# The normalised x of cross attention: turned on TensorE, or loaded features first and normalised there

**Profile.** How to read it: one execution, slowest core, us unless ns; L and a number is a source line. 1 busy time by engine, 2 the same in 40 slices (tenths; PEclk the granted TensorE clock), 3 DMA queues, 4 the chain that set the end, 5 groups by cost and what they waited for, 6 DMA issues and landing times.

```text
span 2132.9 us, 38516 instructions
## 1 busy us (share of the span) xinstructions
PE 1841.1 (86%) x13626; PEld 1307.1 (61%) x13626; DVE 1232.3 (58%) x2501; ACT 961.5 (45%) x3069; POOL 148.4 (7%) x196
## 2 busy tenths in 40 slices
PE   6999999999999999999999999967766667667654
PEld 5788888888878888888888888732111111111123
DVE  5788888788878878888888878641000000000025
ACT  3667666666666666766666666630000000000000
POOL 0010011010010010001001101000000000000000
PEclk9999999999999999999999999989788888888865
DMA  7466566555556656656655655779999999999999
GB/s 218 114 165 158 133 152 170 145 151 146 153 150 155 152 151 151 150 138 168 156 135 148 167 149 145 228 283 419 430 426 425 432 426 422 428 430 422 428 342 391
DMA packets 102488, 519.93 MB, mean 244 GB/s; under 512 B 23005, under 2 KB 23261, under 8 KB 78366
## 3 DMA queue, kind: packets, MB, share of 16 engines
q1 hardware_dynamic: 85772, 459.70, 66.0%
q0 software_dynamic: 11856, 40.38, 5.6%
q10 hardware_dynamic: 4698, 17.76, 2.1%
HBM read 344.99 MB, written 38.40 MB: 180 GB/s over the span
## 4 chain that ended last, share of the span: by engine, by line
PE 59%; DMA 23%; DVE 11%; issue 4%; ACT 2%; SPq 1%; DVEq 0%; POOL 0%; ACTq 0%
DMA ring<-L_ffn_w_in 22%; PE A L729 14%; PE A L738 14%; PE TP L778 8%; PE O L790 5%; PE S L768 5%; PE A L1082 4%; PE M L721 3%; DVE xr L1051 2%; DVE negmax L599 2%; PE M L748 1%; SPq L106 1%; DVE pT L612 1%; PE M L816 1%; PE A L1085 1%
## 5 line engine op out<-in xcount | busy, mean ns | idle before, releaser
L395 ACT ACTIVATE pr<-S,negmax 128x256 f32<-128x256 f32 x1024 | 478.5, 473 | 445.3 <-DVE negmax L599 433.9
L599 DVE TENSOR_REDUCE negmax<-S 128x2 f32<-128x512 f32 x512 | 351.7, 687 | 189.9 <-PE S L768 186.4
L778 PE MATMUL TP<-ident,pr 128*128 128x128 f32 x2048 | 307.6, 273 | 1.1 <-ACT pr L395 1.0
L1082 PE MATMUL A<-ring,hT 128*32 128x512 f32 x1024 | 176.2, 851 | 109.4 <-DMA ring<-L_ffn_w_in 107.0
L778 PEld LDWEIGHTS TP<-ident,pr 128*128 128x128 f32 x2048 | 237.3, 140 | 1.9 <-ACT pr L395 1.2
L729 PE MATMUL A<-xT,w_q 128*128 128x256 f32 x1536 | 218.2, 293 | 3.8 <-DVE w_q L689 3.8
L729 PE MATMUL A<-cT,w_k 128*128 128x256 f32 x1536 | 216.0, 291 | 4.3 <-DVE cT L544 3.0
L768 PE MATMUL S<-k_stack,q_stack 128*128 128x256 f32 x1024 | 210.7, 287 | 9.3 <-issue 3.9
L738 PE MATMUL A<-w_o,oT 128*128 128x512 f32 x768 | 210.6, 409 | 0.7 <-DVE oT L590 0.6
L738 PE MATMUL A<-w_v,cT 128*128 128x512 f32 x768 | 208.4, 407 | 0.0
L729 PEld LDWEIGHTS A<-xT,w_q 128*128 128x128 f32 x1536 | 194.9, 194 | 16.5 <-issue 12.4
(11 more groups left out here) (137 smaller groups left out, 2102.4 us busy)
## 6 DMA issues: line engine op xcount, KB each, us to landing
ring<-L_ffn_w_in SPq DMA_DIRECT2D x136, 1024.0 KB, 27.4
ring<-L_ffn_w_in SPq DMA_DIRECT2D x30, 4096.0 KB, 34.6
q_stack<-qk SPq DMA_DIRECT2D x512, 128.0 KB, 2.3
k_stack<-qk SPq DMA_DIRECT2D x512, 128.0 KB, 2.4
xt<-x_in SPq DMA_DIRECT2D x32, 512.0 KB, 3.6
ct<-ctx_in SPq DMA_DIRECT2D x32, 512.0 KB, 3.8
x<-x_in POOLq DMA_DIRECT2D x32, 512.0 KB, 4.9
x_scratch<-x POOLq DMA_DIRECT2D x32, 512.0 KB, 3.4
```

The costliest lines, as they stand in the source:

```text
L395: last = nc.scalar.activation(pr[:, s % 2, q, :], S[s % 2][:, T * q:T * q + T], ACT.Exp, bias=negmax[:, s % 2, q:q + 1], accum_out=den[:, ...
L599: nc.vector.reduce_max(negmax[:, s % 2, :], S[s % 2][:, :].rearrange("p (q t) -> p q t", q=TT), axis=AX.X, negate=True).then_inc(maxed, 1)
L778: last = turn(TP[hh % 2][:, T * kt + P * qt:T * kt + P * qt + P], pr[:, hh % 2, qt, P * kt:P * kt + P], ident[:])
L1082: last = mm(OP[n][B * c:B * c + B, :], hT[:, n, s, B * c:B * c + B], ring[:, PER * n + KC + c, D * s:D * s + D], start=(s == 0), stop=(s = ...
```

**Starting point.**

| what | value |
|---|---|
| time, median of 3 | 2132.05 us (2129.45 to 2134.32) |
| profiled execution: its own time, its span | 2134.71 us, 2132.9 us |
| TensorE busy, share of the span | 1841.1 us, 86% |
| VectorE busy | 1232.3 us, 58% |
| ScalarE busy | 961.5 us, 45% |
| copies into q_stack, issue to landing | 128 KB, 2.3 us |
| load of xt, issue to landing | 512 KB, 3.6 us |
| store to x_scratch, issue to landing | 512 KB, 3.4 us |

**Task.**

```python
def _layernorm(x, axis=-1, eps=1e-05):
    m = jnp.mean(x, axis=axis, keepdims=True)
    v = jnp.var(x, axis=axis, keepdims=True)
    return (x - m) / jnp.sqrt(v + eps)

# _L0_xattn_ref(q, k, v, ...): projections with biases, softmax(q k / sqrt(32)) v, output projection
# _L0_ffn_ref: softmax over tokens of the gate's logits, top 8 tokens of each expert, their merged
#              row through an expert's two layers with gelu, added back to the picked tokens
x = x + jnp.tanh(g_xattn[0]) * _L0_xattn_ref(_layernorm(x, axis=-1), ctx_1024, ctx_1024, ...)
x = x + jnp.tanh(g_ffn[0]) * _L0_ffn_ref(_layernorm(x, axis=-1), ...)
```

**Patch.** x is loaded twice. Once with tokens on the partitions, into the space of `ct` (`x_nat`; for batch 1 into `x_one`), for the mean and variance alone; once as `xf`, features on the partitions, into the space of `xt`. After the Newton step of LN1 the mean and inverse deviation of each token are stored to DRAM (two DMAs of 4-byte elements per batch) and read back as two rows spread over all partitions (`rows`, one DMA with 2 KB for each partition). VectorE subtracts row 0 (head steps 8 and 10) and multiplies by row 1 (step 10) in place. ScalarE writes the high half of x (step 11) and VectorE the low half (step 14). The turns of x on TensorE and the split out of `M` go, but for batch 0. The high half of ctx moves from VectorE to ScalarE (step 5), its low half to steps 6 and 7; ctx is loaded one batch ahead instead of two. The Newton step of LN2 moves from head step 11 to 12. `lg` and `pickedT` share the space of `rows`.

```diff
@@ SyncE, step(b, g, k)
+            if ahead:
+                after(sp, xT_lo, 2 * (b + 2))
+                sp.dma_start(xf_raw, xf[b + 2]).then_inc(xf_in, 16)
+            if has(b, 0, B - 1):
+                after(sp, n1_sum, min(2 * (b + 3), 2 * B))
+                sp.dma_start(ct[:], ctx[b + 1]).then_inc(c_in, 16)
+            if ahead:
+                after(sp, n1_step, 4 * (b + 3))
+                after(sp, rows_in, 16 * (b + 1))
+                for j in range(2):
+                    sp.dma_start(rows_dram[j].rearrange("t p -> p t"), ln1[:, 12 + j:12 + 2 * TT:2],
+                                 allow_slow_non_contiguous=True).then_inc(rows_out, 16)
             if prep:
                 after(sp, q_lo, 2 * (b + 2))
-                for j in range(2):
-                    after(sp, score, H * b + 4 * j + 4)
-                    fill_stack(j, q_stack, 0, (0, 1, 0, 1), q_in[j])
+                after(sp, score, H * b + 4)
+                fill_stack(0, q_stack, 0, (0, 1, 0, 1), q_in[0])
+            if ahead:
+                after(sp, rows_out, 32 * (b + 2))
+                after(sp, r_m, g if k else g - 1)
+                sp.dma_start(rows[:].rearrange("p a t -> p (a t)"),
+                             rows_dram.rearrange("(a j) t p -> a (j t p)", a=1).broadcast_to([P, 2 * T])).then_inc(rows_in, 16)
+            if prep:
+                after(sp, score, H * b + 8)
+                fill_stack(1, q_stack, 0, (0, 1, 0, 1), q_in[1])
...
-            if has(b, -2, B - 2):
+            if has(b, -1, B - 3):
                 after(sp, cT_lo, 2 * (b + 2))
-                sp.dma_start(ct[:], ctx[b + 2]).then_inc(c_in, 16)
+                sp.dma_start(x_nat, x[b + 3]).then_inc(x_in, 16)
...
-            if has(b, -2, B - 3):
-                after(sp, xT_mm, 2 * (b + 3))
-                load(xt, x[b + 3], x_in)
@@ ScalarE
+        def high_half_ctx(n):
+
+            after(act, c_in, 16 * (n + 1))
+            after(act, v_mm, 2 * n)
+            copy(cT[:, 0, :, :].rearrange("p k t -> p (k t)"), ct[:].rearrange("p k t -> p (k t)")).then_inc(cT_hi, 2)
+
+        def high_half_x(n):
+
+            after(act, n1_out, 2 * (n + 1))
+            after(act, q_mm, 2 * n)
+            copy(xT[:, 0, :, :].rearrange("p k t -> p (k t)"),
+                 xf_raw.rearrange("p k t -> p (k t)")).then_inc(xT_hi, 2)
...
+                if s == 5 and has(b, 0, B - 1):
+                    high_half_ctx(b + 1)
...
+                if s == 11 and ahead:
+                    high_half_x(b + 2)
@@ VectorE
+        def low_half_ctx(n, i):
+
+            after(dve, cT_hi, 2 * n + 2)
+            after(dve, v_mm, 2 * n)
+            nc.vector.tensor_tensor(cT[:, 1, 2 * i:2 * i + 2, :], ct[:, 2 * i:2 * i + 2, :], cT[:, 0, 2 * i:2 * i + 2, :],
+                                    ALU.subtract).then_inc(cT_lo, 1)
+        def spread_row(j):
+
+            return rows[:, j, :].unsqueeze(1).broadcast_to([P, 2, T])
+        def chunk(i):
+
+            return xf_raw[:, 2 * i:2 * i + 2, :]
+        def centre(n, i):
+
+            after(dve, xf_in, 16 * n)
+            after(dve, rows_in, 16 * n)
+            nc.vector.tensor_tensor(chunk(i), chunk(i), spread_row(0), ALU.subtract).then_inc(centred, 1)
+        def stretch(n, i):
+
+            after(dve, centred, 2 * n)
+            nc.vector.tensor_tensor(chunk(i), chunk(i), spread_row(1), ALU.mult).then_inc(n1_out, 1)
+        def low_half_x(n, i):
+
+            after(dve, xT_hi, 2 * n + 2)
+            after(dve, q_mm, 2 * n)
+            nc.vector.tensor_tensor(xT[:, 1, 2 * i:2 * i + 2, :], xf_raw[:, 2 * i:2 * i + 2, :],
+                                    xT[:, 0, 2 * i:2 * i + 2, :], ALU.subtract).then_inc(xT_lo, 1)
...
+                if s in (6, 7) and has(b, 0, B - 1):
+                    low_half_ctx(b + 1, s - 6)
-                if s in (2, 6) and prep:
+                if s in (2, 6) and b == -1:
                     after(dve, v_mm, 2 * (b + 1))
                     after(dve, c_in, 16 * (b + 2))
                     split_ctx(b + 1, (s - 2) // 4)
...
-                if s in (10, 12) and ahead:
-                    after(dve, q_mm, 2 * (b + 2))
-                    both_halves(b + 2, (s - 10) // 2, xT, xT_mm, xT_hi, xT_lo)
+                if s in (8, 10) and ahead:
+                    centre(b + 2, (s - 8) // 2)
+                if s == 10 and ahead:
+                    for i in range(2):
+                        stretch(b + 2, i)
+                if s == 14 and ahead:
+                    for i in range(2):
+                        low_half_x(b + 2, i)
...
-                if s == 11 and fin:
-                    norm_step(b - 1, ln2, n2_guess, n2_step)
+                if s == 12 and fin:
+                    norm_step(b - 1, ln2, n2_guess, n2_step, ln2[:, 30:32])
...
-                if s == 7 and ahead:
-                    norm_apply(b + 2, xt, ln1, n1_step, n1_out)
@@ TensorE
-                if s == 10 and ahead:
-                    after(pe, n1_out, 2 * (b + 3))
-                    after(pe, o_scale, 2 * b + 1)
-                    turn_tiles(xt, 0, xT_mm)
-                if s == 12 and ahead:
-                    after(pe, xT_lo, 2 * (b + 2) + 1)
-                    turn_tiles(xt, 1, xT_mm)
@@ host
+    laid["xf"] = given["x"].reshape(B, T, KC, P).transpose(0, 3, 2, 1)
```

More of the change, by code:

```diff
@@ L126, in tile, with attention_and_routing @@
         return self.nc.alloc_sbuf_tensor_at(name, shape, F32, offset=at)
-def attention_and_routing(nc, st, sh, w1, w2, x, ctx, wq, wk, wv, wo, bo, consts, x2_dram, merged_dram, picked_dram):
+def attention_and_routing(nc, st, sh, w1, w2, x, xf, ctx, wq, wk, wv, wo, bo, consts, rows_dram, x2_dram, merged_dram, picked_dram):
     sb = lambda name, shape, dt=F32: st.enter_context(nc.sbuf_tensor(name, shape, dt))
@@ L146, in attention_and_routing @@
     xt = sh.over("xt", merged_at, [P, TT, D])
+    xf_raw = xt[:].rearrange("p t n -> p (t n)").rearrange("p (k t) -> p k t", k=KC)
     xT = sh.over("xT", merged_at + TT * D, [P, 2, KC, T], F32R)
     ct = sh.over("ct", biases_at, [P, KC, T])
+    x_nat = ct[:].rearrange("p k t -> p (k t)").rearrange("p (t n) -> p t n", t=TT)
     cT = sh.over("cT", biases_at + TT * D, [P, 2, KC, T], F32R)
@@ L165, in attention_and_routing @@
     x2T_last = sh.over("x2T_last", merged_at + (NG - 2) * KC * P, [P, KC, T])
+    x_one = x2T_own[:, 1, :, :].rearrange("p k t -> p (k t)").rearrange("p (t n) -> p t n", t=TT)
     x2T = [x2T_own[:, qq, :, :] for qq in range(GB - 1)] + [x2T_last]
-    lg = sb("lg", [P, T])
+    rows = sb("rows", [P, 2, T])
+    lg = rows[:, 0, :]
+    pickedT = rows[:, 1, :].rearrange("p (a t) -> p a t", a=TT)
     picked = sb("picked", [P, T])
-    pickedT = sb("pickedT", [P, TT, P])
     merged = rden[:].rearrange("p q h d -> p (q h d)")
@@ L194, in attention_and_routing @@
     x_in = sem("x_in")
+    x_one_in, xf_in, rows_out, rows_in, centred = (sem(n) for n in ("x_one_in", "xf_in", "rows_out", "rows_in", "centred"))
     load_w = [sem(f"load_{n}") for n in ("wq", "wk", "wv", "wo")]
@@ L259, in step @@
             prep = has(b, -1, B - 1)
+            ahead = has(b, -1, B - 2)
+            if ahead:
[10 more added lines that the diff above has]
+                                 allow_slow_non_contiguous=True).then_inc(rows_out, 16)
             if prep:
                 after(sp, q_lo, 2 * (b + 2))
-                for j in range(2):
-                    after(sp, score, H * b + 4 * j + 4)
-                    fill_stack(j, q_stack, 0, (0, 1, 0, 1), q_in[j])
+                after(sp, score, H * b + 4)
[8 more added lines that the diff above has]
+                fill_stack(1, q_stack, 0, (0, 1, 0, 1), q_in[1])
             if isinstance(b, int) and b == B - 2:
@@ L292, in _ @@
         sp.dma_start(raw[2], wv).then_inc(load_w[2], 16)
+        sp.dma_start(x_one, x[1]).then_inc(x_one_in, 16)
         sp.dma_start(bo_row, bo.rearrange("(a n) -> a n", a=1)).then_inc(bo_in, 16)
         sp.dma_start(raw[3], wo).then_inc(load_w[3], 16)
-        sp.wait_ge(xT_mm, 2)
-        load(xt, x[1], x_in)
         run_batches(sp, step)
@@ L446, in step @@
                     after(act, r_t, g)
-                    copy(pickedT[:].rearrange("p a t -> p (a t)"), M[:, 0:TT * P]).then_inc(r_tout, 1)
+                    copy(pickedT.rearrange("p a t -> p (a t)"), M[:, 0:TT * P]).then_inc(r_tout, 1)
                 if s == 4 and routing:
@@ L467, in step @@
                     after(act, r_dve, N_RDVE * (g - 1))
-                    nc.scalar.activation(lg[:], M[:, 0:T], ACT.Identity, bias=gb).then_inc(lg_out, 1)
+                    nc.scalar.activation(lg, M[:, 0:T], ACT.Identity, bias=gb).then_inc(lg_out, 1)
                 if s == 0 and attn:
@@ L491, in step @@
                     after(act, r_max, g)
-                    nc.scalar.activation(lg[:], lg[:], ACT.Exp, bias=rt[:, 0:1], accum_out=rt[:, 1:2]).then_inc(r_exp, 1)
```

(45 more changed lines are left out.)

**After the run.** New time over old: 1.0837, so slower.

The changed kernel takes 2311.65 us (2308.36 to 2314.74), against 2133.19 us for the kernel before, measured beside it. The ratio is 1.0837, with a 95% interval of 1.0819 to 1.0855: 178 us slower. The prediction was 2097 us, and its range ended at 2124 us.

What follows compares the result with a forecast made beforehand. TensorE was taken to set the pace of the attention stage, busy 493.9 of 500 us. From 2132 us, 39 for the turns came off and 4 for VectorE's waits went back on: 2097 us, range 2082 to 2124.

Steps and rivals of the forecast that it cites:

- The gain of the turns: TensorE, attention stage: 248 of 256 turns of the normalised x leave, 0.157 us each, saving 38.9 us.
- VectorE level, ScalarE with room: Attention stage, per batch: VectorE's sum stays level within a microsecond; ScalarE gains about 2.5 us, for which it has idle time.
- The expert stage just starts earlier: Expert stage: bound by its weight loads, so it was only to start earlier; no gain or loss of its own given.
- The later Newton step of LN2: Attention stage: moving this step later costs nothing, as the halves of x ahead of it have gone.
- The round trip: LN rows stored to DRAM and read back before head step 8: two landings of some 3.5 us each fit in 10 us.
- The term for waits: Attention stage: 4 us of the gain given back for waits of the tighter VectorE.
- The rival way that was named: Store lands late, VectorE stalls at head step 8: 2.5 us in 31 batches, 78 us, 2171 us; slower in all: 0.09.

**Why the prediction was wrong.**

**The main cause.** The store of the LN rows to DRAM, 512 elements of 4 bytes for each batch, takes over 8 us until the read that waits for it can be issued, and slows a load beside it meanwhile. With the store and the read back left out the kernel takes 2095.3 us; with the same number of elements and packets, but 16 bytes in each, 2104.8 us; as the change has it, 2311.7 us. VectorE, which works in order, stalls once in each of 31 batches: 129.4 us in 24 of them at the first use of the spread rows, and 75.9 us in 7 at the residual add, because a reload of x issued 0.7 us after the store lands in 13.2 to 13.6 us, where it takes 3.8 to 3.9 us in the kernel with neither store nor read. TensorE stops with VectorE: it is idle 99.2 us before the products of the probabilities with v (0.3 us before the change) and 68.4 us before the k projection (4.3 us). The rest of the loss is mostly time at the lower clock, below.

**The gain of the turns: right.** The prediction took 0.157 us for each of 248 turns from the time they cover together, 39 us, less 4 us given back for waits of VectorE, for 2097 us. Without the rows' transfers the kernel took 2095.3 us, 34.8 us under the 2130.2 us of the kernel before beside it. The turns of x cover 41.1 us in the trace before and 2.2 us in that one, 38.9 us less. That about 4 us came back through waits of VectorE isn't shown by itself.

**VectorE level, ScalarE with room: right.** VectorE's work was to stay level within a microsecond of a batch. Over the whole run it is busy 1207.3 us without the rows' transfers and 1232.3 before, 0.8 us less for each of 31 batches. The sum behind the forecast was loose: at 0.69 us for every operation, eight leave and six come, 1.4 us less. But four of those that leave take less than 0.69 us. ScalarE's two copies of 1,024 elements take 1.09 and 1.05 us, 2.1 us in all where 2.5 us had been estimated by doubling.

**The expert stage just starts earlier: right.** In the profiled executions, from the last product of the probabilities with v to the end are 729 us before and 728 us without the rows' transfers, and that product comes 39 us earlier.

**The later Newton step of LN2: not measured by itself.** The prediction put its price at nothing. It is part of the kernel of 2095.3 us, so whatever it costs or gives is inside the 34.8 us.

**The round trip: the step that failed.** The mean and inverse deviation had to be stored and read back in the 10 us between LN1's Newton step and their first use. The prediction said that "two landings of some 3.5 us each fit in 10 us". The 3.5 us were those of transfers of 512 KB in long rows, and were used for a store of 4-byte elements, though that difference was named in the next clause. Measured: 8.7 us from issuing the store to issuing the read, then 5.6 us to land, 14.4 us to the first use. It also left out the queue: SyncE issues copies of q between the store and the read, so that even a store that landed in 1.4 us had its read issued 5.4 us later, and 9.3 of the 10 us were used. The term for waits was sized at 4 us in the run; the two transfers cost 216 us.

The Trainium skill, in "DMA: Bandwidth & Descriptors", section "Rules for kernel authors", says that a strided last dimension becomes one descriptor per element, and advises a contiguous one. The packets agree in number: the kernel with the read but no store has 111416, the one that stores 16 bytes of each partition as one element 115881 and the changed one 128282. So the store adds 144 packets a batch with 128 elements in one DMA, and 544 with 512 elements in two, one for each element and 16 for each DMA. But that number wasn't the cost, as the kernel with 128282 packets and 16-byte elements took 2104.8 us. The Trainium skill, on the same page, section "Specifications", also says that below 512 bytes a transfer is done by read and modify. Elements of 4, 8 and 16 bytes are all below 512, and with 512 elements those of 4 and of 16 bytes differ by 207 us. Whether anything was read and modified, no run here shows.

**The rival way that was named: right in kind, too small.** A late store with VectorE stalling at head step 8, the first use of the spread rows, was priced at 2.5 us a batch and 2171 us; all ways to end slower had a chance of 0.09 together. The stall was 5.4 us (129.4 / 24) where it came there, and there was a second place that the prediction didn't have: 10.8 us (75.9 / 7) behind the reload of x. With the store alone, and nobody waiting for it, the kernel took 2176.0 us, 81 us above the one with neither transfer. The store's harm to a load on another queue was missing from the argument altogether.

**The clock as a follower.** In the stretch from 500 to 1000 us the granted clock is 0.94 in place of 1.00, a mean over stretches at 2.4 GHz (1.00) and at 1.2 GHz (0.50). At one stall behind the reload of x, TensorE stands still from 696.0 to 705.0 us, and the clock is low in that time and still low when the work is back (stretch, its us, then busy time of TensorE and the other engines, clock, DMA share, GB/s):

```profile
700.00:704.00 4.00, 0.00 (x0) 0.00 (x0) 1.68 (x3) 0.30 (x1) 2.28 (x2) 0.50 0.92 217
...
706.00:708.00 2.00, 2.00 (x11) 2.00 (x11) 1.90 (x5) 1.51 (x5) 0.10 (x1) 0.50 0.81 246
```

From 710 us it is 1.00 again. The work behind such a stall is the k projection, which takes 246.2 us in the run where it took 216.0, with the same 1,536 matmuls; the products of the probabilities with v take 150.6 us in place of 138.0. TensorE is busy 1858.7 us in the whole run, 45 us more than the 1813.5 us without the rows' transfers, for the same 13378 matmuls. Without these transfers the stretch is at 1.00 again.

**What to carry to other kernels.**

Price a transfer by the nearest one in element size, not in bytes: a row of scalars stored from 128 partitions, 4 bytes each, isn't a small version of a 512 KB store, and if the trace has none of its kind, the price is unknown and the range must be wide. Put the numbers that go to DRAM side by side in each partition, so that one element holds all of them: the step from 512 elements of 4 bytes to 128 of 16 took 2311.7 us to 2101.6 us here, with the round trip kept (the read then has to cope with their order, which wasn't solved here). And ask of each new transfer not only who waits for it, but which loads are issued beside it.

**What the runs showed of the hardware.**

- Medians from issue to landing: a store from SBUF to DRAM of 2 KB as 128 elements of 16 bytes landed in 1.4 us; each of two DMAs of 256 elements of 16 bytes in 2.5 us, each of two of 128 elements of 8 bytes in 3.1 us. Two of 256 elements of 4 bytes held up the read behind them to 8.5 to 11.2 us after the first was issued.
- That store also delayed a 512 KB load from DRAM that GpSimd issued 0.7 us after it: 13.2 to 13.6 us in the changed kernel, 12.4 to 12.9 us with the store and no read, 3.8 to 3.9 us without both. The median of all 32 such loads, 8.7, 6.0 and 4.9 us in these kernels, also holds those that run beside the read and another load.
- The delay isn't in the store's own packets. In one batch of the changed kernel, whose store was issued at 738.94 us, all its 544 packets start between 739.5 and 741 us, and yet the read, which waits for the store to land, was issued only at 747.65. What passes in between, the trace doesn't show:

```profile
DMA packets 544, 0.00 MB, mean 1 GB/s; under 512 B 544, under 2 KB 544, under 8 KB 544
```

- The packets of the copies behind it stay open longer. The first two lines are of the changed kernel, just after the store's issue and 4 us later, the other two of the kernel with 512 elements of 16 bytes, 0 and 4.7 us after its store's issue at 677.64. The last two numbers are the engines' busy share and GB/s: in the later stretches, a share of 1.42 and of 0.63 at nearly the same rate, far under the 427 GB/s of the expert stage. So it isn't bytes that the engines wait for:

```profile
739.00:741.00 2.00, 2.00 (x13) 1.73 (x12) 1.97 (x4) 2.00 (x8) 0.00 (x0) 1.00 0.15 1
743.00:745.00 2.00, 2.00 (x13) 1.77 (x12) 0.67 (x3) 0.33 (x1) 0.00 (x0) 1.00 1.42 158
```

```profile
677.60:679.60 2.00, 2.00 (x13) 1.73 (x12) 1.89 (x5) 2.00 (x8) 0.00 (x0) 1.00 0.15 4
682.30:684.00 1.70, 1.70 (x12) 1.49 (x11) 0.93 (x2) 0.20 (x1) 0.00 (x0) 1.00 0.63 145
```

- Reading one 2 KB row of DRAM into all 128 partitions, 256 KB in all, landed in 3.9 us and made the run 3.4 us longer, with overlapping intervals.
